# Node statistics by batch-norm instructions, and node tables with transposes ahead, two places each and products of 96 rows

**Profiler page.** One profiled execution on the slowest core, in us unless ns is written; L12 is line 12 of the kernel. 1 busy time (PEld: TensorE's weight loads), 2 busy tenths in 40 slices (PEclk: granted clock), 3 DMA queues, 4 the chain that ended last, 5 costly groups with the idle time before them and its releaser, 6 DMA issues. The chain is left out here.

```text
span 6751.0 us, 151143 instructions
## 1 busy us (share of the span) xinstructions
PE 5096.2 (75%) x39221; PEld 4322.6 (64%) x39221; DVE 4892.8 (72%) x17817; ACT 2126.4 (31%) x5377; POOL 3570.8 (53%) x3508
## 2 busy tenths in 40 slices
PE   3998999735555557677777727849999999999664
PEld 2777777524444444566666514549999999999553
DVE  4888888555555652677777567769999999999665
ACT  1000000110000000000000007838888888888200
POOL 1777777257777750577777400026666666666200
PEclk8999999866666666799999865579999999999898
DMA  1333333112222220122222213324444444444343
GB/s 52 86 87 85 87 88 86 29 49 62 62 63 63 63 49 5 52 66 66 66 66 66 41 52 88 84 76 129 129 128 128 128 128 128 129 128 129 110 154 97
DMA packets 405002, 571.18 MB, mean 85 GB/s; under 512 B 110481, under 2 KB 246218, under 8 KB 404830
## 3 DMA queue, kind: packets, MB, share of 16 engines
q1 hardware_dynamic: 244766, 287.21, 14.9%
q0 software_dynamic: 143872, 255.90, 13.8%
q10 hardware_dynamic: 16320, 27.59, 1.2%
HBM read 497.49 MB, written 72.78 MB: 84 GB/s over the span
## 5 line engine op out<-in xcount | busy, mean ns | idle before, releaser
L557 POOL DMA_INDIRECT e_rows<-table_dram,e_idx x1632 | 1597.8, 979 | 548.8 <-issue 507.1
L1997 POOL DMA_INDIRECT message_rows_dram<-x_row,x_pidx x816 | 846.8, 1038 | 690.0 <-ACT x_row L2091 489.9
L770 POOL DMA_INDIRECT e_rows<-table_dram,e_idx x816 | 818.9, 1004 | 248.4 <-issue 246.6
L2054 PE MATMUL bank<-x_w,x_hid 128*128 128x128 f32 x6528 | 831.9, 276 | 5.8 <-ACT x_hid L2099 5.8
L2054 PEld LDWEIGHTS bank<-x_w,x_hid 128*128 128x128 f32 x6528 | 811.8, 192 | 24.6 <-ACT x_hid L2099 6.3
L813 PE MATMUL bank<-e_rows,e_hot 128*128 128x160 f32 x1632 | 435.9, 437 | 514.1 <-DMA e_rows<-table_dram,e_idx 254.9
L627 PE MATMUL bank<-e_hot,e_prod_v 128*96 128x96 f32 x4896 | 790.2, 271 | 0.0
L622 PE MATMUL bank<-e_hot,e_prod_s 128*128 128x128 f32 x3264 | 718.8, 303 | 67.0 <-DVE l_acc_x L690 43.8
L577 ACT ACTIVATE e_hid<-bank 128x256 f32<-128x256 f32 x408 | 156.3, 383 | 1940.3 <-PE bank L600 1937.0
L669 DVE TENSOR_TENSOR e_prod_s<-bank,e_rows 128x128 f32<-128x128 f32 x1632 | 462.8, 284 | 360.5 <-DMA e_rows<-table_dram,e_idx 359.7
L813 PEld LDWEIGHTS bank<-e_rows,e_hot 128*128 128x128 f32 x1632 | 366.7, 287 | 551.7 <-issue 281.1
(11 more groups left out here) (400 smaller groups left out, 9907.9 us busy)
## 6 DMA issues: line engine op xcount, KB each, us to landing
x_ea<-in_attr64T SPq DMA_DIRECT2D x408, 128.0 KB
x_scaled<-attn_rows_dram SPq DMA_DIRECT2D x408, 128.0 KB
e_rows<-table_dram,e_idx POOLq DMA_INDIRECT x2448
a_row<-message_rows_dram ACTq DMA_DIRECT2D x204, 132.0 KB, 3.0
a_row<-message_rows_dram SPq DMA_DIRECT2D x204, 132.0 KB, 2.6
e_attr<-in_attr64T SPq DMA_DIRECT2D x408, 64.0 KB
g_wide<-low_rows_dram SPq DMA_DIRECT2D x204, 128.0 KB, 2.9
x_attn_wide<-attn_rows_dram SPq DMA_DIRECT2D x408, 64.0 KB
```

The lines of the kernel that those rows point to most:

```text
L557: nc.gpsimd.indirect_dma_start(rows[:, k.h4, j, :], None, t.table, bass.IndirectOffsetOnAxis(ap=idx[:, k.h4, j:j + 1], axis=0)).then_inc(r ...
L770: nc.gpsimd.indirect_dma_start(rows[:, k.h4, j, :], None, t.table, bass.IndirectOffsetOnAxis(ap=idx[:, k.h4, j:j + 1], axis=0)).then_inc(r ...
L1997: nc.gpsimd.indirect_dma_start(a.rows, bass.IndirectOffsetOnAxis(ap=pidx[:, k.h2, j:j + 1], axis=0), row[:, k.h2, j, :], None).then_inc(se ...
L2054: nc.tensor.matmul(o[:, s * O:(s + 1) * O], hid[:, s, c, e], w2[:, s, c, :], start=(j % 2 == 0 and s == 0 and c == 0), stop=False, skip_gr ...
```

**Starting point.**

- median of 3 runs: 6765.67 us (6762.26 to 6780.24)
- the profiled execution: 6752.76 us, span 6751.0 us
- busy in the span: PE 5096.2, PEld 4322.6, DVE 4892.8, ACT 2126.4, POOL 3570.8 us
- mean granted clock of TensorE: 0.861
- HBM: 497.49 MB read, 72.78 MB written

**Task.**

```python
def _layernorm(x, axis=-1, eps=1e-05):
    m = jnp.mean(x, axis=axis, keepdims=True)
    v = jnp.var(x, axis=axis, keepdims=True)
    return (x - m) / jnp.sqrt(v + eps)
...
h = jnp.maximum(_layernorm(x, axis=-1), 0.0)
x = x + _L0_gnn_ref(h, node_vec1, src, dst, ...)   # then L1, L2 and L3, each with a new h
...
# the node part of L0 (L2 is alike, with 64 columns in sc_s): four linear maps of each node
sc_s = s @ sc_ws * a * _inv(S_IN)
sc_v = jnp.einsum('nci,cd->ndi', v, sc_wv) * a[:, :, None] * _inv(V_IN)
h_s = s @ lin1_ws * a * _inv(S_IN)
h_v = jnp.einsum('nci,cd->ndi', v, lin1_wv) * a[:, :, None] * _inv(V_IN)
```

**Change tried.** The statistics are made by one bn_stats and one bn_aggr for each of the 25 tiles; centred values are no longer written, and ScalarE's Relu takes x itself with a scale and a bias for each node (nb = -mean x rs). In node_tables the loops are written out; TensorE's order becomes transposes 0, transposes 1, products 0, transposes 2, products 1 and so on; hT and tab have two places each; the products signal, and are scaled, tile by tile; and the product of the scalars takes 96 rows, of which 32 are zero, in place of 64.

```diff
@@ statistics, called four times: by node_tables, table_plain, node_tables and attention_nodes @@
-def center(core, t, name, xm, rstd):
+def statistics_of_x(core, t, name, rs, nb):
     nc = core.nc
-    s_dve, s_var, s_std = (core.sem(f"{name}_{n}") for n in ("stat_dve", "var_ready", "std_ready"))
+    s_dve, s_stat, s_var, s_std = (core.sem(f"{name}_{n}") for n in ("stat_dve", "stats", "var_ready", "std_ready"))
     with ExitStack() as ctx:
-        sq = core.sb(f"{name}_sq", [P, NT, D], F32, ctx)
-        m = core.sb(f"{name}_mean", [P, NT], F32, ctx)
-        v = core.sb(f"{name}_var", [P, NT], F32, ctx)
+        st = core.sb(f"{name}_st", [P, NT, 6], F32, ctx)
+        mv = core.sb(f"{name}_mv", [P, NT, 2], F32, ctx)
         std = core.sb(f"{name}_std", [P, NT], F32, ctx)
+        eps = core.sb(f"{name}_eps", [P, 1], F32, ctx)
         block = ctx.enter_context(nc.Block())
         @block.vector
         def _(dve):
             link = linker(dve, s_dve)
-            link(nc.vector.tensor_reduce(m[:], t.x[:], AX.X, ALU.add))
-            link(nc.vector.tensor_scalar(m[:], m[:], 1.0 / D, None, ALU.mult))
-            link(nc.vector.tensor_tensor(xm[:], t.x[:], m[:].unsqueeze(2).broadcast_to([P, NT, D]), ALU.subtract))
-            link(nc.vector.tensor_tensor(sq[:], xm[:], xm[:], ALU.mult))
-            link(nc.vector.tensor_reduce(v[:], sq[:], AX.X, ALU.add))
-            nc.vector.tensor_scalar(v[:], v[:], 1.0 / D, EPS, ALU.mult, ALU.add).then_inc(s_var, 1)
+            nc.vector.memset(eps[:], EPS)
+            for u in range(NT):
+                last = nc.vector.bn_stats(st[:, u, :], t.x[:, u, :])
+            last.then_inc(s_stat, 1)
+            dve.wait_ge(s_stat, 1)
+            for u in range(NT):
+                last = nc.vector.bn_aggr(mv[:, u, :], st[:, u, :])
+            last.then_inc(s_var, 1)
             dve.wait_ge(s_std, 1)
-            link(nc.vector.reciprocal(rstd[:], std[:]))
+            link(nc.vector.reciprocal(rs[:], std[:]))
+            link(nc.vector.scalar_tensor_tensor(out=nb[:], in0=mv[:, :, 0], scalar=-1.0, in1=rs[:], op0=ALU.mult,
+                                                op1=ALU.mult))
         @block.scalar
         def _(act):
             act.wait_ge(s_var, 1)
-            nc.scalar.activation(std[:], v[:], ACT.Sqrt).then_inc(s_std, 1)
+            nc.scalar.activation(std[:], mv[:, :, 1], ACT.Sqrt, bias=eps[:, 0:1]).then_inc(s_std, 1)
...
@@ node_tables @@
-    S = {n: core.sem(f"{name}_{n}") for n in ("h_ready", "turned", "turned_copied", "lin", "lin_copied", "stored")}
+    S = {n: core.sem(f"{name}_{n}") for n in (
+        "h_ready", "turned", "turned_copied", "lin", "lin_copied", "spare_rows")}
+    stored = [core.sem(f"{name}_stored{h}") for h in range(2)]
     width = 64 + n_sc
     with ExitStack() as ctx:
-        xm = core.sb(f"{name}_xm", [P, NT, D], F32, ctx)
-        rstd = core.sb(f"{name}_rstd", [P, NT], F32, ctx)
-        center(core, t, name, xm, rstd)
+        rs = core.sb(f"{name}_rs", [P, NT], F32, ctx)
+        nb = core.sb(f"{name}_nb", [P, NT], F32, ctx)
+        statistics_of_x(core, t, name, rs, nb)
         h = core.sb(f"{name}_h", [P, NB, D], F32, ctx)
-        hT = core.sb(f"{name}_hT", [96, NB, 2, P], F32, ctx)
-        tab = core.sb(f"{name}_tab", [P, NB, D], F32, ctx)
+        hT = core.sb(f"{name}_hT", [96, 2, NB, 2, P], F32, ctx)
+        tab = core.sb(f"{name}_tab", [P, 2, NB, D], F32, ctx)
         block = ctx.enter_context(nc.Block())
         turned = [core.bank[u // 2][:, 256 * (u % 2):256 * (u % 2) + 256] for u in range(NB)]
         lin = [core.bank[3 + u] for u in range(NB)]
         @block.scalar
         def _(act):
-            with act.Fori(0, NI) as i:
-                act.wait_ge(S["turned"], i + 1)
+            for i in range(NI):
+                if i:
+                    act.wait_ge(S["turned"], i)
                 for u in range(NB):
                     tile = i * NB + u
-                    nc.scalar.activation(h[:, u, 0:64], xm[:, ds(tile, 1), 0:64], ACT.Relu, scale=rstd[:, ds(tile, 1)])
+                    nc.scalar.activation(h[:, u, 0:64], t.x[:, tile, 0:64], ACT.Relu, scale=rs[:, tile:tile + 1],
+                                         bias=nb[:, tile:tile + 1])
                     last = nc.scalar.activation(
                         h[:, u, 64:D].rearrange("p (i c) -> p c i", i=3),
-                        xm[:, ds(tile, 1), 64:D].rearrange("p a (c i) -> p (a c) i", i=3), ACT.Relu,
-                        scale=rstd[:, ds(tile, 1)])
+                        t.x[:, tile, 64:D].rearrange("p (c i) -> p c i", i=3), ACT.Relu,
+                        scale=rs[:, tile:tile + 1], bias=nb[:, tile:tile + 1])
                 last.then_inc(S["h_ready"], 1)
         @block.tensor
         def _(pe):
-            pe.sem_inc(S["turned"], 1)
-            pe.sem_inc(S["lin"], 1)
-            with pe.Fori(0, NI) as i:
+            def turn(i):
                 pe.wait_ge(S["h_ready"], i + 1)
-                pe.wait_ge(S["turned_copied"], i + 1)
+                if i:
+                    pe.wait_ge(S["turned_copied"], i)
                 for u in range(NB):
                     nc.tensor.transpose(turned[u][0:96, P:2 * P], h[:, u, 64:D], t.ident[:])
                     last = nc.tensor.transpose(turned[u][0:64, 0:P], h[:, u, 0:64], t.ident[:])
                 last.then_inc(S["turned"], 1)
-                pe.wait_ge(S["turned_copied"], i + 2)
-                pe.wait_ge(S["lin_copied"], i + 1)
+            pe.wait_ge(S["spare_rows"], 1)
+            turn(0)
+            for i in range(NI):
+                if i + 1 < NI:
+                    turn(i + 1)
+                else:
+                    pe.wait_ge(S["turned_copied"], i + 1)
                 for u in range(NB):
-                    nc.tensor.matmul(lin[u][:, 0:width], hT[0:64, u, 0, :], weights[0:64, 0, 0:width], start=True,
+                    if i:
+                        pe.wait_ge(S["lin_copied"], (i - 1) * NB + u + 1)
+                    nc.tensor.matmul(lin[u][:, 0:width], hT[:, i % 2, u, 0, :], weights[0:96, 0, 0:width], start=True,
                                      stop=False, skip_group_check=True)
-                    last = nc.tensor.matmul(lin[u][:, width:width + 192], hT[0:96, u, 1, :], weights[0:96, 1, 0:192],
-                                            start=False, stop=True, skip_group_check=True)
-                last.then_inc(S["lin"], 1)
+                    nc.tensor.matmul(lin[u][:, width:width + 192], hT[:, i % 2, u, 1, :], weights[0:96, 1, 0:192],
+                                     start=False, stop=True, skip_group_check=True).then_inc(S["lin"], 1)
         @block.vector
         def _(dve):
-            dve.sem_inc(S["turned_copied"], 1)
-            dve.sem_inc(S["lin_copied"], 1)
-            with dve.Fori(0, NI) as i:
-                dve.wait_ge(S["turned"], i + 2)
-                dve.wait_ge(S["lin"], i + 1)
+            def copy_turned(i):
+                dve.wait_ge(S["turned"], i + 1)
+                if i > 1:
+                    dve.wait_ge(S["lin"], (i - 1) * NB)
                 for u in range(NB):
-                    nc.vector.tensor_copy(hT[0:64, u, 0, :], turned[u][0:64, 0:P])
-                    last = nc.vector.tensor_copy(hT[0:96, u, 1, :], turned[u][0:96, P:2 * P])
+                    nc.vector.tensor_copy(hT[0:64, i % 2, u, 0, :], turned[u][0:64, 0:P])
+                    last = nc.vector.tensor_copy(hT[:, i % 2, u, 1, :], turned[u][0:96, P:2 * P])
                 last.then_inc(S["turned_copied"], 1)
-                dve.wait_ge(S["lin"], i + 2)
-                dve.wait_ge(S["stored"], i * 16 + 16)
+            nc.vector.memset(hT[64:96, :, :, 0, :], 0.0).then_inc(S["spare_rows"], 1)
+            copy_turned(0)
+            for i in range(NI):
+                if i + 1 < NI:
+                    copy_turned(i + 1)
+                if i > 1:
+                    dve.wait_ge(stored[i % 2], i // 2 * 16)
                 for u in range(NB):
                     tile = i * NB + u
-                    a = t.attr[:, ds(tile, 1)]
-                    nc.vector.tensor_scalar(tab[:, u, 0:64], lin[u][:, 0:64], a, None, ALU.mult)
-                    nc.vector.tensor_scalar(tab[:, u, 64:D], lin[u][:, width:width + 96], a, None, ALU.mult)
-                    nc.vector.tensor_scalar(t.sc[:, ds(tile, 1), 0:n_sc].rearrange("p a c -> p (a c)"),
-                                            lin[u][:, 64:width], a, None, ALU.mult)
-                    last = nc.vector.tensor_scalar(t.sc[:, ds(tile, 1), n_sc:n_sc + 96].rearrange("p a c -> p (a c)"),
-                                                   lin[u][:, width + 96:width + 192], a, None, ALU.mult)
-                last.then_inc(S["lin_copied"], 1)
+                    a = t.attr[:, tile:tile + 1]
+                    dve.wait_ge(S["lin"], tile + 1)
+                    nc.vector.tensor_scalar(tab[:, i % 2, u, 0:64], lin[u][:, 0:64], a, None, ALU.mult)
```

(30 more changed lines are left out.)

**Predicted.** VectorE was taken to bound the statistics, TensorE the node tables' groups, both between barriers. Savings of 40 + 35 + 33 + 4 = 112 us off 6765.67 gave 6654 us, range 6634 to 6688.

**After the run.** Run time went down by 1.8%.

| | before | after |
|---|---|---|
| median | 6765.67 us | 6648.96 us (6639.9 to 6660.81, 5 runs) |
| ratio | | 0.9824, 95% interval 0.9807 to 0.984 |
| the profiled execution | 6752.76 us, span 6751.0 us | 6644.46 us, span 6642.7 us |
| mean granted clock | 0.861 | 0.865 |

The account below looks back on a forecast made before the run.

Parts of the forecast that it names:

- Statistics, 40 us, from bn_stats and bn_aggr in rows of 25: Statistics between barriers, set by VectorE alone: some 8 us in place of 18, 10 us less, four times, 40 us.
- Equal rows take the idle time out of the products, 1.76 to 1.2 us a tile: Node tables: without changes of rows, a tile's two products on TensorE were expected to take 1.2 us, not 1.76.
- With transposes ahead TensorE then never waits: Node tables: TensorE's own products and transposes set the group, 6.0 + 2.2 = 8.2 us in place of 15.6.
- The clock's rise, counted as a quarter of 16 us: Node tables: if TensorE's clock rises, VectorE's 6.4 us bounds a group; each stage loses about 8 us more, a quarter counted.
- 35 and 33: Forecast savings in us of the node tables in the first layer and, with narrower products, the third.
- The way to slower, a lower clock in the edge stages: Edge stages: a lower granted clock makes 5096.2 us of TensorE work 3% longer, 150 us back, 6805 us; slower 0.02.

**Why the time fell by 117 us, and what the prediction had right and wrong.**

The main cause is in the node tables, the two stretches in which TensorE and VectorE had waited for each other by groups of five tiles. Together they went from 169.8 to 89.2 us, 80.6 of the 116.3 us that the touched stretches lost. The largest part of it that was tried by itself is the signal tile by tile: without it the two stretches take 36.3 us more, without equal rows 17.8 us more, without the transposes ahead 10.4 us more. These parts overlap and need not add up to 80.6. The new statistics gave the other 40.4 us, less 4.7 us that ScalarE lost. The prediction had 6654 us and the kernel took 6648.96 us, but the parts of the sum were not all as it put them. Two paces of TensorE come up below: the long one, with transposes 0.21 us apart, and the short one, with 0.11 us.

- **Statistics, 40 us, from bn_stats and bn_aggr in rows of 25: right.** The four stretches fell from 76.9 to 36.5 us, 40.4 us. A bn_stats of 160 columns took 0.23 us and a bn_aggr 0.07 us in a row, as the prediction had worked out from another stage's 128 and 256 columns. The kernel with the new statistics alone took 6729.5 us, 33.3 us less than the kernel before, timed beside it.
- **Missing: what the bias costs ScalarE.** The sum had no term for it. Each activation took 100 ns more (332 to 432 ns for 64 columns), and with the bias left out in the second layer it went back. There ScalarE alone sets the stretch, which took 17.5 us in place of 12.8, so 4.7 us of the gain were lost. With the new statistics alone each of the two node tables' stretches took 1.0 us more. The Trainium skill has this price: "ScalarE: Activation LUTs", in the section What ACT_TABLE_LOAD costs, says that each pointer operand of one value per partition adds about 93 ns. The trace agrees, with 100 ns.
- **Equal rows take the idle time out of the products, 1.76 to 1.2 us a tile: right.** The new statistics and 96 rows in the old schedule took 1.17 us a tile at the long pace, and 31 us less over both tables than the new statistics alone; the changed kernel put back to 64 rows took 1.77 us a tile and 18 us more. The Trainium skill, "TensorEngine Tiling (Array Packing)", section Key Properties, says that a change of the tiling mode drains TensorE. That fits the 0.33 and 0.44 us of idle time at each change between 64 and 96 rows and their absence at equal rows; that a 64-row and a 96-row product here are two such modes is not shown by any run, and from transposes of 128 rows to products of 96 no such idle time stands.
- **"With transposes ahead TensorE then never waits": the step that failed.** Of the three parts tried by themselves the transposes ahead are the smallest. With the old order put back and all else kept, the tables took 10.4 us more of the 80.6, and the kernel 6653.9 us, not clearly apart from the changed one. With whole-group signals put back and the transposes still ahead, they took 36.3 us more and the kernel 6674.8 us: in one group VectorE waited 3.06 us for all products, and TensorE then 3.69 us for all scaling. It is the tile-by-tile signal that lets products and scaling overlap. About 17 of the 36.3 us, an estimate, came by way of TensorE's pace: behind its longer idle time it went back to the long pace, and a group's products took 4.2 to 5.2 us from first to last start in place of 2.4 to 2.7 us at the short pace. The prediction reckoned a group as the longer of two engines' own work, which assumes that overlap, and credited it to the transposes. From the old schedule with the new statistics and 96 rows to the changed kernel the tables lose 51.7 us; 10.4 and 36.3 are what each of the two is worth with the other in place, and what the written-out loops and the second places add was not tried apart.
- **The clock's rise, counted as a quarter of 16 us: undersized.** TensorE did reach the short pace, transposes 0.11 us apart in place of 0.21, at 62 to 65 us in the first layer; in the third the granted clock went from 0.50 (1.2 GHz) to 0.92 (most of it 2.4 GHz), after transposes, then products without idle time. It fell back for one group in each layer (0.52 from 76 to 79.5 us, 0.61 from 2625 to 2629 us), at no cost, since VectorE had no gap. VectorE's own work then bounds a group, as forecast for that case, with 5.8 us between stores (three periods with copies, and a last one without). The tables fell by 41.7 and 38.9 us against 35 and 33, 12.6 us more than forecast where 4 had been added. The undersized clock and the missed 4.7 us of ScalarE cancelled in part: 40 + 35 + 33 + 4 = 112 was forecast, 40.4 + 80.6 - 4.7 = 116.3 measured.
- **The way to slower, a lower clock in the edge stages: did not come.** It was put as the strongest way for the kernel to get slower. The mean granted clock was 0.861 before and 0.865 after, and the first layer's edge stage took 1184.7 and 1182.0 us.

**What to carry to other kernels.**

Where two engines each wait for the other by whole groups, ask first for the size of the signal, not for the order of the work: in the stretches, signals tile by tile were worth 36 us here and transposes ahead 10 us (25.9 and 4.9 us by the medians, which scatter by some 10 us). Count in this what the waiting does to TensorE's pace, here about half of the 36 us. Padding a short product with rows of zeros to the row count of its neighbour can pay, when the trace has idle time called issue before each weight load and the row counts alternate. Before folding a subtraction into ScalarE's bias, count the activations that set a stretch's length: each took 100 ns more.

**What the hardware showed that was not expected.**

- The kernels with less idle time between products reached TensorE's short pace sooner. In the first layer those with 96 rows changed from 0.21 to 0.11 us a transpose by 65 us, the old schedule among them; of those with 64 rows the new schedule changed at 83 us and the old one never did. In the third layer the new schedule with 64 rows did reach it and the old one did not. No kernel changed the idle time and nothing else, so that it is the cause is not shown.
- Idle time called issue, 0.33 to 0.44 us, stood at changes between products of 64 and of 96 rows and at the step from 128 rows to 64, but not at the step from 128 rows to 96.
- The recorded granted clock was 1.00 at the start of the first layer's node tables while transposes were 0.21 us apart (in the kernel before up to 96 us); only the spacing told the pace there. Later record and spacing agree: 0.52 from 76 to 79.5 us at 0.21 us, and in the third layer 0.50 at 0.21 us and 1.00 from 2614 to 2620 us at 0.11 us.
- A bias operand costs an activation 100 ns, for 64 and for 96 columns alike.
